# Eight-core two-block transformer stage: row-sum reciprocals of the first attention sent through a row store in DRAM

**Profiler page.** One profiled execution on the slowest core, in us unless ns is written; L12 is line 12 of the kernel. 1 busy time (PEld: TensorE's weight loads), 2 busy tenths in 40 slices (PEclk: granted clock), 3 DMA queues, 4 the chain that ended last, 5 costly groups with the idle time before them and its releaser, 6 DMA issues. The chain is left out here.

```text
span 316.1 us, 6362 instructions; the slowest of 8 cores (313.1 to 316.1 us)
## 1 busy us (share of the span) xinstructions
PE 277.6 (88%) x2293; PEld 191.8 (61%) x2293; DVE 201.8 (64%) x543; ACT 192.7 (61%) x429; POOL 67.7 (21%) x77
## 2 busy tenths in 40 slices
PE   4847668698989999999999999899888898899876
PEld 1611337484656657567677757666776776666755
DVE  3492374138768768584854431887489769887674
ACT  4530794238797878778698875320443468888631
POOL 6000000005743635344350101002001005300000
PEclk9995558879999999999999999999999999999999
DMA  7999999910875839595948999991030000000000
GB/s 190 304 316 347 326 339 282 305 39 0 156 152 93 163 65 182 183 209 162 223 124 205 276 328 329 348 366 47 2 87 0 2 0 0 3 0 3 2 1 17
DMA packets 15525, 48.78 MB, mean 154 GB/s; under 512 B 2214, under 2 KB 5606, under 8 KB 11526
## 3 DMA queue, kind: packets, MB, share of 16 engines
q1 hardware_dynamic: 15302, 48.26, 54.4%
q10 hardware_dynamic: 192, 0.12, 0.2%
HBM read 37.23 MB, written 0.13 MB: 118 GB/s over the span
## 5 line engine op out<-in xcount | busy, mean ns | idle before, releaser
L1233 ACT ACTIVATE scr<-SS,nmax 128x512 f32<-128x512 f32 (+1 forms) x96 | 65.5, 683 | 7.7 <-DVE nmax L1367 7.7
L1367 DVE CUSTOM_DVE_ANT_0 SS<-PS,W 128x512 f32<-128x512 f32 x64 | 43.3, 685 | 28.1 <-PE PS L1026 25.5
L1073 PE MATMUL PS<-ident,scr 128*128 128x128 f32 x352 | 55.1, 277 | 1.4 <-DVE PT L981 1.0
L1073 PEld LDWEIGHTS PS<-ident,scr 128*128 128x128 f32 x352 | 41.1, 141 | 23.9 <-issue 17.5
L290 PE MATMUL PS<-ident 128*128 128x128 f32 x288 | 40.7, 292 | 4.0 <-DVEq L236 1.7
L290 PEld LDWEIGHTS PS<-ident 128*128 128x128 f32 x288 | 37.6, 204 | 7.9 <-DVEq L236 2.1
L341 PE MATMUL PS<-W,hTm 128*8 128x128 f32 x512 | 19.7, 312 | 7.2 <-DMA W<-in_w 6.8
L321 PE MATMUL PS<-W,mTm 128*8 128x256 f32 x256 | 18.7, 441 | 8.0 <-DMA W<-in_w 7.2
L983 ACT ACTIVATE PT_even<-PS 128x512 f32<-128x512 f32 x32 | 19.0, 594 | 9.2 <-PE PS L1073 9.2
L983 ACT ACTIVATE PT_odd<-PS 128x512 f32<-128x512 f32 x32 | 19.0, 593 | 8.7 <-PE PS L1073 8.7
L341 PEld LDWEIGHTS PS<-W,hTm 128*8 128x8 f32 x512 | 14.2, 100 | 12.1 <-DMA W<-in_w 9.0
(11 more groups left out here) (238 smaller groups left out, 540.0 us busy)
## 6 DMA issues: line engine op xcount, KB each, us to landing
W<-in_w SPq DMA_DIRECT2D x31, 1024.0 KB, 17.1
KH_odd<-gat SPq DMA_DIRECT2D x16, 128.0 KB, 3.1
KL_odd<-low_bits SPq DMA_DIRECT2D x16, 128.0 KB, 3.7
wqkv<-in_wqkv SPq DMA_DIRECT2D x1, 1536.0 KB, 25.4
KH_even<-gat SPq DMA_DIRECT2D x12, 128.0 KB, 3.1
KL_even<-low_bits SPq DMA_DIRECT2D x12, 128.0 KB, 3.9
W<-in_w SPq DMA_DIRECT2D x2, 512.0 KB, 35.1
QS_odd<-scr SPq DMA_DIRECT2D x8, 128.0 KB, 4.0
```

What stands on the lines that cost most here:

```text
L1073: last = e.transpose(PS[:, 2 + u % 2, k * P:(k + 1) * P], PP[:, u % 4, k * P:(k + 1) * P], ident[:, :])
L1233: e.activation(PP[:, u % 4, 0:wd_], scaled(U)[:, 0:wd_], ACT.Exp, bias=nmax[:, u % 4:u % 4 + 1], scale=-1.0, accum_out=sums[:, n % 2, u:u ...
L1367: e.tensor_tensor_reduce(scaled(U)[:, 0:wd_], PS[:, score_bank(w, U), 0:wd_], bias, scale=scale, scalar=BIG, op0=ALU.add, op1=ALU.min, acc ...
```

**Starting point.**

| | before |
|---|---|
| time, median of 3 runs (lowest to highest) | 317.51 us (316.02 to 319.82) |
| the profiled execution: time / span of its slowest core | 317.8 us / 316.1 us |
| busy in the span: PE / DVE / ACT / POOL | 277.6 / 201.8 / 192.7 / 67.7 us |
| stretch 100 to 175 us (first attention): PE / DVE / ACT / POOL busy | 75.00 / 49.44 / 61.75 / 29.10 us |
| same stretch: granted PE clock, busy share of the 16 DMA engines, rate | 1.00, 0.72, 164 GB/s |
| stretch 175 to 190 us: DMA share, rate | 0.97, 307 GB/s |
| stretch 190 to 205 us: DMA share, rate | 1.01, 338 GB/s |

**Task.**

```python
attn = softmax(scores + kb, axis=-1)          # (4, 16, 512, 512)
out  = einsum('bhqk,bhkd->bhqd', attn, v)
out  = out.transpose(0, 2, 1, 3).reshape(4, 512, 1024) @ out_w.T
```

**Patch.** Groups 0 to 5 of the first attention no longer use `spread` on POOL, the four transposes on PE and the copy on ACT. SP writes the group's 128 x 8 reciprocals, 4 bytes at a time, to a row of 1,024 floats in DRAM (`store_row`), and reads each head's 512 floats back, repeated over 64 partitions, straight into `RS` (`spread_row`). The store is issued between a coming group's K stacks and its Q stacks, the reads after the Q stacks and ahead of that round's weight load. Groups 6 and 7, and the whole second attention, stay as they were.

```diff
+        row_stored, row_spread = sem("a0_row_stored"), sem("a0_row_spread")
+        row_store = nc.dram_tensor("row_store", (2, NU * P), F32).ap()
+        ROWS_BY_DMA = (NB[0] - 2, 0)
+        def rows(w, n):
+            return n + 1 - ROWS_BY_DMA[w]
...
                 if k == 0:
                     at(e, g_(0, "v_ready"), n - 2)
-                else:
-                    at(e, g_(0, "rsum_ready"), n - 3)
...
             def rsums(n):
-                e.wait_ge(g_(w, "recip_spread"), n + 1)
-                at(e, g_(w, "rsum_ready"), n)
+                e.wait_ge(g_(w, "recip_spread"), rows(w, n))
+                at(e, g_(w, "rsum_ready"), rows(w, n) - 1)
                 if w == 0:
-                    e.wait_ge(g_(0, "k_rotated"), min(n + 4, NB[0]))
+                    e.wait_ge(g_(0, "k_rotated"), NB[0])
...
-                    if n >= 1 and u == RSUMS_AT:
+                    if n > ROWS_BY_DMA[w] and u == RSUMS_AT:
                         rsums(n - 1)
...
-                    if u == RSUMS_COPY_AT and n >= 1:
+                    if u == RSUMS_COPY_AT and n > ROWS_BY_DMA[w]:
                         rsums(n - 1)
...
             def out_t(n):
                 e.wait_ge(g_(w, "out_in_psum"), n + 1)
-                e.wait_ge(g_(w, "rsum_ready"), n + 1)
+                if n < ROWS_BY_DMA[w]:
+                    e.wait_ge(row_spread, 32 * (n + 1))
+                else:
+                    e.wait_ge(g_(w, "rsum_ready"), rows(w, n))
...
-                if n >= 1:
+                if n > ROWS_BY_DMA[w]:
                     spread(n - 1)
...
+        def store_row(e, n):
+            e.wait_ge(g_(0, "recip_ready"), n + 1)
+            at(e, row_spread, 32 * (n - 1))
+            e.dma_start(row_store[n % 2].rearrange("(u p) -> p u", p=P), rsum[:, n % 2, :],
+                        allow_slow_non_contiguous=True).then_inc(row_stored, 16)
+        def spread_row(e, n):
+            e.wait_ge(row_stored, 16 * (n + 1))
+            at(e, g_(0, "outT_ready"), n)
+            for h in range(2):
+                row = row_store[n % 2, S * h:S * (h + 1)].unsqueeze(0).broadcast_to([64, S])
+                e.dma_start(RS[64 * h:64 * h + 64, :], row).then_inc(row_spread, 16)
...
             for n in range(1, NB[0]):
-                for k in (1, 0):
-                    for part in range(2):
-                        stacks(e, n, k, part)
+                for part in range(2):
+                    stacks(e, n, 1, part)
+                if n >= 2:
+                    store_row(e, n - 2)
+                for part in range(2):
+                    stacks(e, n, 0, part)
+                if n >= 2:
+                    spread_row(e, n - 2)
```

More of the change, by code:

```diff
@@ L921, in build @@
                  "probsT_ready_dve"))
+        HB = (2, 4)
+        NB = (8, 4)
         QK = ("q", "k")
@@ L927, in g_ @@
             return names[(w, n)]
-        HB = (2, 4)
-        NB = (8, 4)
+        row_stored, row_spread = sem("a0_row_stored"), sem("a0_row_spread")
[3 more added lines that the diff above has]
+            return n + 1 - ROWS_BY_DMA[w]
         QT = (TB, TO)
@@ L1236, in rsums @@
             def rsums(n):
-                e.wait_ge(g_(w, "rsum_in_psum"), n + 1)
+                e.wait_ge(g_(w, "rsum_in_psum"), rows(w, n))
                 at(e, g_(w, "outT_ready"), n)
@@ L1470, in att_dve @@
                 e.wait_ge(g_(w, "out_in_psum"), N + i)
-                e.wait_ge(g_(w, "rsum_ready"), N)
+                e.wait_ge(g_(w, "rsum_ready"), rows(w, N - 1))
                 if w == 0:
@@ L1485, in spread @@
                 e.wait_ge(g_(w, "recip_ready"), n + 1)
-                at(e, g_(w, "rsum_in_psum"), n)
+                at(e, g_(w, "rsum_in_psum"), rows(w, n) - 1)
                 shape = [P, QT[w], HB[w], P // HB[w]]
```

**Forecast.** The prediction took TensorE's instructions to bound the first attention: about 3.5 us won from the transposes against 7 us lost to late Q stacks, +3.5 us in the sum, predicting 320.0 us, range 313.5 to 329.0.

**Outcome.** The edit cost 23.3% of the run time.

The changed kernel takes 390.38 us (median of 4 runs, 385.61 to 391.33), the kernel before 316.76 us beside it: a ratio of 1.233, 95% interval 1.225 to 1.240. The profiled execution took 390.85 us; its slowest core has a span of 389.1 us. In some executions, of any of these kernels, the cores of one die show a lower granted clock than those of the other and the time is longer (349.15 us in one execution of the kernel before), and ratios leave these out. The six groups' 24 transposes are gone (2,269 matmuls, 2,293 before).

The account below looks back on a forecast made before the run.

Parts of the forecast that it names:

- TensorE bounds the first attention, and its transposes are on the path: First attention, 100 to 175 us: TensorE is busy throughout; dropping 24 transposes takes about 3.5 us off the path.
- The Q stacks stand behind the store, with a slack of some 2.8 us: SP's queue: Q stacks land 4.0 us later behind the store, overrunning the 2.8 us slack by 1.2 us per group.
- At that price the store takes 1024 x 53 / 16 = 3.4 us: Store of 1,024 4-byte pieces: at 53 ns a packet, from q10's 640-byte packets, it takes 3.4 us of all sixteen engines.
- the forecast's own 3.5: Net change of the whole kernel: 7 us lost on Q stacks against 3.5 us won, +3.5 us in the sum.
- The other tail of the prediction: Store: if issuing or writing 4-byte pieces takes twice as long, the kernel loses over 20 us.
- No price for the reads, as TensorE did not wait for weights: Reads back, ahead of weight loads on a queue full from 175 to 205 us: added traffic, no price allowed.

**Why the prediction had the direction right and the size wrong.**

The prediction was 320 us, with a range of 313.5 to 329; measured were 390.4 us. The main cause of the outcome is the store's 1,024 writes of 4 bytes at neighbouring addresses in DRAM. With the stores alone added, the kernel before took 386.9 us, and with the same packets written 512 bytes apart 317.4 us in one execution; a store landed 9.7 to 29.3 us after its issue in the one and 4.7 to 6.6 us in the other, on core 2.

- **TensorE bounds the first attention, and its transposes are on the path: right.** With the store left out and only the reads kept, the first attention ended 3.0 us sooner (194.9 us, 197.9 before) and took 2.6 us less; with the store in pieces of 32 bytes it took 3.1 us less. About 3.5 us had been forecast.
- **The Q stacks stand behind the store, with a slack of some 2.8 us: the mechanism is right.** In one group of the changed kernel (core 2) the reads, which wait for the store, went out 16.35 us after it, and TensorE started on the Q stacks 14 us after their issue where it had been 6. Ahead of the scores of six groups it stood idle for 4.4 to 11.0 us each, and started each time 0.1 us after the last landing of the stacks.
- **"At that price the store takes 1024 x 53 / 16 = 3.4 us": the step that failed.** It took the time of packets of 640 bytes on another queue, multiplied it by a count, and treated the store as work of the DMA engines. (Those were not the smallest packets either: the page before counts 2,214 under 512 bytes. And 317.5 plus the forecast's own 3.5 is 321 us, not 320.) The count is not what costs. Written 512 bytes apart the same pieces took the kernel to 317.4 us, written to SBUF to 319.3 us, one execution each, where this step forecast 7 us lost. And the time to completion, which was not estimated at all, is several times larger than 3.4 us: on core 2 the reads went out 13.4 to 17.6 us after the store, and in 16 us of one such wait the engines counted as 91% busy at 31 GB/s. On that core TensorE's idle time before the scores adds up to 46.8 us for the six stores. Its first attention is longer by 61 us; the other 14 us are matmuls that were busy for longer (140.2 us, 126.3 before) at a granted clock of 0.84 in it, 1.00 before. The other tail of the prediction, twice the price per piece and a loss of over 20 us, was the right direction for the wrong reason.
- **No price for the reads, as TensorE did not wait for weights: right for the first attention when the reads stood alone, wrong behind a slow store and at the end of the queue.** On the slowest core of the changed kernel VectorE stood 10.8, 9.5 and 9.1 us for the reads of three groups. With the reads alone it did not, but the kernel took 319.7 us, 0.6% more than before, and the 3.0 us gained had been given back in the second expert layer. There VectorE waited 5.0 us (0.7 before, on the slowest cores) for the gate weights that come last on the full queue, and TensorE 2.9 us for VectorE. The prediction had looked for waits of TensorE on weights and had not asked what VectorE waits for. With these weights issued ahead of the last two large loads the kernel took 315.2 us, a ratio of 0.9925.
- **A term that was missing: the clock.** Between 100 and 175 us, where TensorE had been busy throughout at a granted clock of 1.00 and now stood idle for a third of the time, the granted clock was 0.78 on core 2. On the slowest core it was 0.87 through all that follows the attention, and that part took 126.3 us there against 118.2 before, some 8 us of the 74. Why is open: from 270 to 370 us cores 0 and 1 had 0.85 and the other six, with gaps of the same kind behind them, 1.00.

The Trainium skill, "DMA: Bandwidth & Descriptors", section "Specifications", says that below 512 bytes a DMA engine does read-modify-write. By that rule alone the pieces of 4 bytes should suffer in both layouts, and pieces of 32 bytes too; here only the 4-byte neighbours do. The rule would fit if read-modify-writes of the same block had to wait for each other, which no run here shows directly. The same page, section "Anatomy of one DMA — SWDGE (gpsimd) path", says of a DMA issued by GpSimd that its semaphore waits for the last byte to be confirmed in its target, and that this is slowest for HBM, the DRAM here. The traces agree for this store of SyncE: its packets had nearly all started within 2 us, and its semaphore was seen 16 us after the issue; the same pieces written to SBUF landed in 4.0 to 4.7 us on core 4, and written apart to DRAM in 4.6 to 7.0 us on that core.

Still open: whether it is the shared 512-byte block, a smaller unit, or one bank of the memory that serialises the writes, as the spread-out layout also covers 512 KB; and how much of it comes from eight cores doing this at once. Why the reads after a slow store landed late on some cores, as on the slowest, is open too. With the row written in 32-byte pieces they did not (store and reads landed within 5.1 us on the slowest core), so I take it for the same cause, but it was not isolated.

**What to carry to other kernels.**

A DMA with many tiny writes to DRAM is priced by when it completes, not by its bytes or by what its packets take on an engine; look at where the pieces land as well as how many they are, and turn the layout so that each partition writes its run whole (32-byte runs: 4.65 us from store to reads, against 16.35 us; there the number of the pieces, their size and their order changed together). What stood behind the slow store on its queue waited with it, so such a DMA should not stand ahead of data that the bounding engine needs within a few microseconds; the store that landed within 6.6 us did no harm there. When a gain on the bounding engine does not reach the end, look for the next in-order wait of every engine, above all at the tail of a full DMA queue: with the reads alone, moving 176 KB ahead of 2 MB gave 4.5 us (319.7 to 315.2 us).

**What the runs showed of the hardware that was not expected.**

- 6 x 1,024 writes of 4 bytes per core at consecutive DRAM addresses cost 69 us (386.9 against 317.7 us); the same number 512 bytes apart cost nothing that one execution can show (317.4 against 317.75 us), in SBUF 1.6 us in one execution (319.3 against 317.7 us).
- While such a store is outstanding the profile can count the DMA engines as busy (91.3% of 16 us on core 2) though they move 31 GB/s. On the slowest core the share between 100 and 175 us was 0.56 at 88 GB/s, where the kernel before had 0.72 at 164 GB/s: the rate shows the trouble on both, the share does not.
- 128 pieces of 32 bytes, which lie side by side in DRAM as well, do not show it (319.6 us with the reads, 319.7 us with the reads and no store).
